# A new instruction order on all five engines of a four-layer graph network, with the output stores begun by ScalarE

### Which function is being tuned?

```python
# x: (128, 64, 512), adj: (64, 64), all weights 512 x 512 per product, float32
h = relu(layernorm(x)); x = x + norm_adj @ (h @ W0) + b0
h = relu(layernorm(x)); q, k, v = h @ Wq.T, h @ Wk.T, h @ Wv.T
rel = adj.T * (q @ k.T);  x = x + (rel / norm(rel, axis=2)) @ v
h = relu(layernorm(x)); q, k, v = split(h @ w_qkv)            # 8 heads of 64
o = (softmax(mask(q @ k.T / 8)) @ v) @ w_proj + b_proj
x = x + o + layernorm(o) * gamma + beta
h = relu(layernorm(x)); q, k, v = h @ Wq + bq, h @ Wk + bk, h @ Wv + bv
x = x + softmax(q @ k.T / 8 + mask) @ v
```

### What does the change do?

The calls are the same (in layer 0 to 3 and in the set-up); their order in the five lists is new, and `store_rows`, the DMA that writes a tile of the result, is begun from ScalarE's list and no longer from SyncE's. On TensorE adj0, and query(3) against out1(2) and out1(3), change places; layer 3's scores stand behind the border of the body now, which leaves them in the same sequence. The diff, cut to its core (VectorE and GpSimd shown around the border of a body):

```diff
@@ SyncE
-            def store_rows(g, t):
-                sp.wait_ge(z_read, NZ * g + Z_A[3] + t + 1)
-                sp.dma_start(y_rows[bass.ds(g * ROWS + t * P, P), :], x_late[:, t, :]).then_inc(y_stored[t], 16)
...
                 if a:
                     turn_rows(2, ga, 1)
+                    turn_rows(2, ga, 2)
+                if b:
+                    load_rows(gb, 3)
+                if a:
+                    turn_rows(2, ga, 3)
                 if is_group(ga, 0):
                     load_weights(9)
-                if b:
-                    load_rows(gb, 2)
-                if is_group(gb, 0):
-                    load_bias0()
-                if a:
-                    turn_rows(2, ga, 2)
-                    turn_rows(2, ga, 3)
+                if is_group(gb, 0):
+                    load_biases()
                 if p:
                     turn_weights(3, gp, 0)
...
-                    store_rows(gp, 0)
-                    store_rows(gp, 2)
...
-                if is_group(gb, 0):
-                    load_weights(2)
                     load_weights(1)
-                    load_biases()
-                if p:
-                    store_rows(gp, 1)
-                    store_rows(gp, 3)
-                if is_group(gb, 0):
-                    load_weights(3)
@@ TensorE
                 if p:
+                    scores(3, gp, 0)
+                    scores(3, gp, 1)
+                    value(3, gp, 1)
+                    scores(3, gp, 2)
+                    scores(3, gp, 3)
                     value(3, gp, 2)
                     value(3, gp, 3)
+                if b:
+                    adj0(gb, 0)
+                    adj0(gb, 1)
                 if a:
                     query(2, ga, 0)
                 if p:
                     attend(3, gp, 0)
                 if a:
                     query(2, ga, 1)
+                if b:
+                    adj0(gb, 2)
                 if p:
                     attend(3, gp, 1)
                 if a:
                     query(2, ga, 2)
+                if b:
+                    adj0(gb, 3)
                 if p:
                     attend(3, gp, 2)
                 if a:
                     query(2, ga, 3)
-                if b:
-                    adj0(gb, 0)
-                    adj0(gb, 1)
                 if p:
                     attend(3, gp, 3)
                 if a:
                     key(2, ga, 0)
                     key(2, ga, 1)
-                if b:
-                    adj0(gb, 2)
-                    adj0(gb, 3)
-                if a:
                     key(2, ga, 2)
                     key(2, ga, 3)
...
                     out1(gb, 1)
-                    out1(gb, 2)
                 if a:
                     query(3, ga, 0)
-                if b:
-                    out1(gb, 3)
-                if a:
                     query(3, ga, 1)
                     query(3, ga, 2)
+                if b:
+                    out1(gb, 2)
+                    out1(gb, 3)
+                if a:
                     query(3, ga, 3)
...
                     value(3, ga, 0)
-                    scores(3, ga, 0)
-                    scores(3, ga, 1)
-                    value(3, ga, 1)
-                    scores(3, ga, 2)
-                    scores(3, ga, 3)
@@ ScalarE
+            def store_rows(g, t):
+                act.wait_ge(z_read, NZ * g + Z_A[3] + t + 1)
+                act.dma_start(y_rows[bass.ds(g * ROWS + t * P, P), :], x_late[:, t, :]).then_inc(y_stored[t], 16)
+
...
                 if a:
+                    key_hi(2, ga, 1)
+                    key_hi(2, ga, 2)
+                    key_hi(2, ga, 3)
+                if p:
+                    store_rows(gp, 2)
+                    store_rows(gp, 3)
+                if a:
+                    exp(2, ga, 0)
                     exp(2, ga, 1)
+                    exp(2, ga, 2)
+                    value_hi(2, ga, 0)
                     weights_hi(2, ga, 0)
...
+                    exp(3, ga, 0)
+                if n:
+                    relu0(gn, 0)
+                    relu0(gn, 1)
                 if a:
                     exp(3, ga, 1)
+                    weights_hi(3, ga, 0)
                     value_hi(3, ga, 1)
-                    weights_hi(3, ga, 0)
                     value_hi(3, ga, 2)
                     weights_hi(3, ga, 1)
                     exp(3, ga, 2)
-                    value_hi(3, ga, 3)
-                    exp(3, ga, 3)
-                    weights_hi(3, ga, 2)
-                    weights_hi(3, ga, 3)
...
                 if n:
                     adj0_hi(gn, 0)
+                    relu0(gn, 2)
+                if a:
+                    value_hi(3, ga, 3)
+                    weights_hi(3, ga, 2)
+                    exp(3, ga, 3)
+                    weights_hi(3, ga, 3)
+                if b:
+                    query_hi(2, gb, 0)
+                if n:
                     relu0(gn, 3)
+                    adj0_hi(gn, 1)
...
+                if a:
+                    store_rows(ga, 0)
+                    store_rows(ga, 1)
                 if b:
                     key_hi(2, gb, 0)
@@ VectorE
-                if b:
-                    mean(0, gb, 2)
-                    stats(0, gb, 3)
+                if p:
+                    value_lo(3, gp, 3)
+                    result(gp, 0)
+                if is_group(gb, 0):
+                    conv_flat("W0")
+                if p:
+                    weights_lo(3, gp, 3)
+                if a:
+                    query_lo(2, ga, 0)
                 if p:
                     result(gp, 1)
...
+                if n:
+                    mean(0, gn, 3)
+                    adj0_lo(gn, 0)
+                if a:
                     value_lo(3, ga, 2)
+                    weights_lo(3, ga, 2)
...
-                if n:
-                    stats(0, gn, 0)
-                    mean(0, gn, 0)
...
-                if a:
-                    result(ga, 0)
-                    value_lo(3, ga, 3)
-                    weights_lo(3, ga, 3)
@@ GpSimd
                 if p:
-                    softmax_shift(3, gp, 2)
+                    normalise(3, gp, 2)
                     softmax_shift(3, gp, 3)
-                    normalise(3, gp, 2)
...
+                if n:
+                    root(0, gn, 0)
...
+                if n:
+                    root(0, gn, 1)
                 if a:
                     softmax_shift(3, ga, 0)
                     softmax_shift(3, ga, 1)
                     normalise(3, ga, 0)
                     normalise(3, ga, 1)
+                    softmax_shift(3, ga, 2)
+                if n:
+                    root(0, gn, 2)
```

More of the change, by code:

```diff
@@ L322, in body @@
                     turn_weights(2, ga, 1)
+                if is_group(gb, 0):
+                    load_bias0()
+                    load_weights(2)
+                    load_weights(3)
                 if b:
+                    turn_rows(1, gb, 0)
                     turn_rows(1, gb, 1)
@@ L633, in body @@
                     out1(gb, 1)
-                    out1(gb, 2)
                 if a:
                     query(3, ga, 0)
+                    query(3, ga, 1)
+                    query(3, ga, 2)
                 if b:
+                    out1(gb, 2)
                     out1(gb, 3)
                 if a:
-                    query(3, ga, 1)
-                    query(3, ga, 2)
                     query(3, ga, 3)
@@ L795, in attn2_hi @@
                    .then_inc(attn_hi, 1)
+            def store_rows(g, t):
+                act.wait_ge(z_read, NZ * g + Z_A[3] + t + 1)
+                act.dma_start(y_rows[bass.ds(g * ROWS + t * P, P), :], x_late[:, t, :]).then_inc(y_stored[t], 16)
             def body(gn, gb, ga, gp):
-                n, b, a = gn is not None, gb is not None, ga is not None
+                n, b, a, p = gn is not None, gb is not None, ga is not None, gp is not None
                 if a:
+                    key_hi(2, ga, 1)
[6 more added lines that the diff above has]
+                    exp(2, ga, 0)
                     exp(2, ga, 1)
+                    exp(2, ga, 2)
+                    value_hi(2, ga, 0)
                     weights_hi(2, ga, 0)
-                    value_hi(2, ga, 0)
-                    exp(2, ga, 2)
+                    weights_hi(2, ga, 1)
                 if b:
                     relu1(gb, 0)
-                if a:
-                    weights_hi(2, ga, 1)
-                    weights_hi(2, ga, 2)
-                if b:
                     relu1(gb, 1)
@@ L817, in body @@
                 if a:
+                    exp(2, ga, 3)
                     attn2_hi(ga, 0)
+                    weights_hi(2, ga, 2)
                     value_hi(2, ga, 2)
@@ L865, in body @@
                     query_hi(3, ga, 2)
-                    query_hi(3, ga, 3)
                 if b:
                     relu2(gb, 1)
-                if is_group(gb, 0):
```

(203 more changed lines are left out.)

168 lines of the change are left out of this document (58 added, 110 removed).

### Where does the old version spend its time?

The page is one execution under the profiler, slowest core; times in us unless marked ns, Lnnn a source line. Parts: engine busy times, 40 slices in busy tenths (PEclk is TensorE's granted clock), DMA queues, the critical chain, the costliest instruction groups (busy, mean ns, idle before and its releaser), DMA issues.

```text
span 2195.1 us, 39697 instructions
## 1 busy us (share of the span) xinstructions
PE 2047.1 (93%) x15473; PEld 1073.8 (49%) x15473; DVE 1531.6 (70%) x2699; ACT 977.3 (45%) x1521; POOL 1142.7 (52%) x1565
## 2 busy tenths in 40 slices
PE   6699999999999999999999999999999999999957
PEld 3354545455454545545545454545545445454433
DVE  5676776767667776776767677676776766677664
ACT  3444445354444535445354444535444453444422
POOL 5264655536455563645646465553645646464442
PEclk9899999999999999999999999999999999999988
DMA  4532344344344432444344234533434344334433
GB/s 145 167 59 56 69 79 87 62 72 85 63 68 78 93 63 58 78 75 80 63 81 84 54 68 87 88 58 65 84 65 78 70 81 82 55 69 70 77 58 58
DMA packets 497403, 166.48 MB, mean 76 GB/s; under 512 B 474560, under 2 KB 474560, under 8 KB 497216
## 3 DMA queue, kind: packets, MB, share of 16 engines
q1 hardware_dynamic: 497216, 163.94, 39.5%
HBM read 29.66 MB, written 16.78 MB: 21 GB/s over the span
## 4 chain that ended last, share of the span: by engine, by line
PE 64%; DVE 12%; DMA 8%; POOL 5%; ACT 4%; issue 4%; SPq 3%; POOLq 0%; DVEq 0%; ACTq 0%
PE bank_p L373 34%; PE bank_b L373 20%; DMA pt<-prow 4%; DMA ht<-h 3%; PE bank_b L420 3%; PE bank_z L523 2%; PE bank_b L461 2%; PE bank_z L543 2%; DVE row_sum L1121 2%; POOL h L1490 2%; SPq L259 2%; DVE work L1112 1%; DVE row_max L1117 1%; DVE bn L997 1%; DVE prow L1133 1%
## 5 line engine op out<-in xcount | busy, mean ns | idle before, releaser
L373 PE MATMUL bank_p<-ht,Q_hi 128*128 128x512 f16 x1024 | 308.6, 383 | 36.6 <-DMA ht<-h 36.6
L373 PE MATMUL bank_p<-V_hi,ht 128*128 128x512 f16 x1024 | 317.7, 379 | 0.0
L1431 POOL TENSOR_SCALAR var_eps<-mean_var 128x1 f32<-128x1 f32 x320 | 84.8, 265 | 446.6 <-DVE mean_var L1002 437.2
L373 PE MATMUL bank_p<-ht,K_hi 128*128 128x512 f16 x1024 | 304.6, 379 | 0.0
L1449 POOL TENSOR_TENSOR work<-work,row_max 128x512 f32<-128x512 f32 x128 | 141.0, 1106 | 221.7 <-DVE row_max L1117 221.7
L1434 POOL TENSOR_TENSOR rstd<-var_eps,neg_half 128x1 f32<-128x1 f32 x320 | 205.0, 641 | 26.6
L373 PE MATMUL bank_p<-ht,Q_lo 128*128 128x512 f16 x512 | 196.0, 383 | 0.0
L373 PE MATMUL bank_p<-ht,K_lo 128*128 128x512 f16 x512 | 194.0, 379 | 0.0
L373 PE MATMUL bank_p<-V_lo,ht 128*128 128x512 f16 x512 | 194.0, 379 | 0.0
L373 PE MATMUL bank_p<-P_hi,ht 128*128 128x512 f16 x512 | 161.1, 387 | 15.6 <-DVE ht L1015 15.6
L373 PEld LDWEIGHTS bank_p<-ht,Q_hi 128*128 128x128 f16 x1024 | 97.7, 99 | 150.0 <-issue 42.6
(11 more groups left out here) (148 smaller groups left out, 4857.7 us busy)
## 6 DMA issues: line engine op xcount, KB each, us to landing
x_in<-in_x_dram SPq DMA_DIRECT2D x64, 256.0 KB, 2.8
out_dram<-x_late SPq DMA_DIRECT2D x64, 256.0 KB, 2.7
ht<-h SPq DMA_TRANSPOSE x192, 3.1
pt<-prow SPq DMA_TRANSPOSE x192, 4.4
x_mid<-in_L_gnn_weight_dram SPq DMA_DIRECT2D x1, 1024.0 KB, 5.8
work<-in_L_gnn_Wk_dram SPq DMA_DIRECT2D x1, 1024.0 KB, 9.0
x_late<-in_L_gnn_Wq_dram SPq DMA_DIRECT2D x1, 1024.0 KB, 11.0
x_mid<-in_L_gnn_Wv_dram SPq DMA_DIRECT2D x1, 1024.0 KB, 5.7
```

Source lines behind the costliest of these rows:

```text
L373: mm = pe.matmul(dst, lhs[a], rhs[b], start=(n == 0), stop=(n == 3 * len(pairs) - 1))
L1431: pool.tensor_scalar(var_eps[:, L, t:t + 1], mean_var[:, L, t, 1:2], LN_EPS, None, ALU.add)\
```

### What were the times without the change?

| | |
|---|---|
| time, median of 3 | 2193.06 us (2191.01 to 2194.11) |
| the profiled execution's own time | 2197.01 us |
| its span in the profile | 2195.1 us |
| TensorE (PE) busy | 2047.1 us, 93% |
| VectorE (DVE) busy | 1531.6 us, 70% |
| GpSimd (POOL) busy | 1142.7 us, 52% |
| ScalarE (ACT) busy | 977.3 us, 45% |
| share of the chain that ended last | PE 64%, DVE 12%, DMA 8%, POOL 5%, ACT 4% |

### Did it help?

New time over old: 0.9754, so faster.

| | before | after |
|---|---|---|
| time, median | 2193.59 us (2191.01 to 2195.24) | 2139.47 us (2137.39 to 2141.32) |
| ratio, 95% interval | | 0.9754 (0.9737 to 0.9771) |
| second measurement | 2200.76 us | 2139.22 us, 0.9718 (0.9697 to 0.9740) |
| span in the profile | 2195.1 us | 2135.5 us |
| TensorE busy | 2047.1 us | 2037.6 us |

A forecast was written before the change was run, and what follows sets the result against it. The prediction took TensorE to bound the middle of the kernel, so only idle time could be won: 2193 - 20 (layer 3's attend) + 3 (new waits) = 2176 us, range 2152 to 2204.

The forecast's parts named there:

- That TensorE bounds the middle and only its idle time can be won: Between 1000 and 2000 us TensorE is busy 962.42 of 1000 us; its instructions stay, so only idle time can go.
- That adj0 fills the waits before layer 3's attend: Four adj0, about 1 us a tile, now stand ahead of layer 3's attends: 20 of 31.7 us idle should go.
- That layer 2's waits stay because TensorE's order there stays: Around layer 2's attends and project2 TensorE's order is unchanged, so idle of 18.0 and 14.7 us was left.
- That the stores lie off the path: SyncE's transposes are behind softmax, not the stores; ScalarE, 45% busy, should find results 0 and 1 written; no size given.
- The allowance of +3 us for first and last groups and new waits: First and last groups, whose weight loads are reordered, and other new waits were expected to add 3 us.
- The way to the slower side, ScalarE held up between exp and weights_hi: In layer 3, relu0 and adj0_hi hold attend back 1.5 us more than filling saves, in 14 bodies: 2214 us.

### Why was the prediction wrong?

**The measured outcome and its cause.** The kernel went from 2193.6 to 2139.5 us, 54 us or 2.5% faster; 2176 us had been forecast. Two small pieces of the change make all of it. One is the place of adj0, the products with the normalised adjacency, in TensorE's list, with the calls that feed and read it: put back alone it costs 37 us (2176.8 us). The other is the order of four transposes in SyncE's queue: put back alone it costs 27 us (2166.7 us), and made alone in the kernel before it gains 23 us (ratio 0.9896). With both put back the time is that of before, at a ratio of 1.0006 (0.9991 to 1.0020). The 59.6 us between the two profiled spans are, in the 15 bodies from the first group to the last, 24.2 us of TensorE's waits before layer 3's attend, 18.7 before layer 2's attend and project2, 5.4 of other idle time (most of it one wait in the start-up) and 10.2 of busy time, and 1.1 us outside them. The prediction had 20 us for the first of these, 3 us lost for new waits, and nothing for the rest.

**That TensorE bounds the middle and only its idle time can be won: right as to the bound, not quite as to the sum.** In the 15 bodies TensorE's idle time fell from 86.1 to 37.8 us, 48.3 of the 58.5 us won. The other 10.2 us are busy time, of the same matmuls. 5.5 us of it are project2's (244.2 us before, 238.7 after), and there the clock shows: its granted level fell to 0.50 at three places of these bodies before, each at a late attend or project2 of layer 2, and at none in the profile after. What the rest is was not settled. The prediction had no term for busy time.

**That adj0 fills the waits before layer 3's attend: right, and mis-sized.** The prediction took 20 of 31.7 us, since the reordered softmax calls might come a little later. The waits fell by 24.2 us, to 7.5. The reason for the discount was not empty: with adj0 alone put back they were 37.2 us, 5.5 more than before, so something in the new order is later, but adj0 has room for that too. Undoing adj0 costs 36.6 us in the 15 bodies: 29.7 us of waits before layer 3's attend, 3.4 us in the start-up (17.4 us of waiting for 14.0) less 2.1 before layer 2's attend, and 5.7 us of busy time. The prediction argued that each wait is smaller than the work put ahead of it. For the third that does not hold as said, 1.38 us against about 1 us; what counts is the sum so far, and 0.70, 1.34 and 2.72 us of waiting stood against about 2, 3 and 4 us of adj0. That supported more of the term than was taken.

**That layer 2's waits stay because TensorE's order there stays: wrong, and the step that failed.** The 18.0 us before layer 2's attend and the 14.7 us before project2, the product that reads it, were set at zero gain. What TensorE waits for is set by the lists of the engines that feed it, and SyncE's had a swap there. In the body that was followed, the transpose of tile 3's softmax weights was ready to go at 1068.71 us and started at 1069.92, behind a transpose of layer 1's rows of tile 0; and the late landing of those rows, at 1071.8, held ScalarE's relu1(2) and relu1(3), behind which stands the copy that project2(2) needs. The whole diff had the swap of turn_rows(1, 0) and turn_weights(2, 2); the cut of it that is printed leaves it out. The waits in that body, 1.70 and 0.93 us, were the bound of what it could win directly, 2.63 us a body. Made alone in the kernel before, the swap is worth 23 us: the wait before project2 fell from 15.6 to 0.3 us in the 15 bodies and that before layer 2's attend from 18.8 to 16.0. No run parts the two links, the late start of the weights and the late landing of the rows.

**That the stores lie off the path: borne out as far as a gain goes.** With them back on SyncE the kernel took 2134.4 us, at a ratio of 0.9711, and the kernel after 0.9718 in its second measurement.

**The allowance of +3 us for first and last groups and new waits: nothing of it came.** In the start-up a wait of 18.2 us gave way to 14.0 us of waits, and outside the 15 bodies the two spans differ by 1.1 us in favour of after.

**The way to the slower side, ScalarE held up between exp and weights_hi: it did not come.** In one group at the same point of the kernel the attends of layer 3 ran 4.27, 4.18 and 3.50 us apart after, against 4.09, 4.83 and 5.08 before, and without waits.

What is left open: by their ratios to before, 0.9900 and 0.9858 against 0.9754 and 0.9718 for the kernel after, the two pieces cost 32 to 40 and 23 to 31 us, so their sizes are known to some 4 us only. In the 15 bodies they add up (36.6 and 29.4 us alone, 65.6 both), yet with both put back these bodies took 1953.9 us in the profile and before 1946.8, though the medians on one chip are 2201.7 and 2200.8 us. The clock fell at seven places in the one profile and at three in the other, and the kernel before ran from 2188.3 to 2205.2 us; what sets at how many places it falls was not tested.

### What carries over to other kernels?

When a reorder is judged, the unchanged order of the busiest engine says nothing about its waits: take each of its waits in one body, follow it back by the chain of waits to the queue or engine that ended it, and look in the diff for a swap there. A queue of transposes is such a list, since each entry waits for its own semaphores ahead of all that come behind it; work that is ready late should not stand ahead of work that the bottleneck waits for. And work that depends on nothing near, like adj0 here, belongs in the bottleneck's list ahead of a wait that is set by a serial chain of transfers.

### What did the runs show of the hardware?

- Waits of 1 to 3 us in an otherwise full TensorE can cost twice. In the kernel after with the four transposes in their old order, waits of 2.44 and 1.59 us followed each other; within the second the granted clock fell, and it was 0.50 from 802 to 805 us: 8 matmuls of 512 columns started in these 3 us, and 16 at 1.00 six microseconds later. Over 15 bodies the clock fell at six places there, at three in the kernel before and at none in the profile after; project2's matmuls had a mean of 400, 387 and 379 ns, and TensorE was busy for 1862.1, 1860.7 and 1850.5 us. Of the 20 such places in these bodies of eight profiles none was at a wait of layer 3, which were 1.7 us at most. A wait of this size needn't cost clock: in the kernel before, waits of 1.70 and 0.93 us at 1074 us left it at 1.00. That 0.50 and 1.00 are 1.2 and 2.4 GHz is what the Trainium skill states, page "TensorE: Matmul & The Clock Gate", section "What's actually happening"; by that rule a matmul at the lower level takes twice as long, and the count of 8 against 16 agrees.
- The transposes of layer 3's softmax weights hold SyncE's queue one after another, a median 1.87 us each before and 1.86 after. The 8 of a body, two a tile, took 15.67 us in one body before and 15.59 in one after. That is part of the chain which adj0 now covers: in that body before, a transpose begun at 1009.96 landed 4.27 us later, and ScalarE's next write of weights, which waits for it, started at 1014.31. The Trainium skill, page "DMA: Bandwidth & Descriptors", section "Latency and other measured facts", says that two transposes in flight on different queues corrupt each other's output without a hang. By that rule ScalarE's queue could not take some of them at the same time; no run here tried it.
- A second queue for 64 stores of 256 KB changed nothing that was measured: a ratio of 0.9718 with it and 0.9711 without.
